# Two slots of an attention pipeline issued as one round on TensorE

## What was changed

Two consecutive slots become one round. TensorE issues both score tiles, then the first two maximum tiles of the two slots, then the scratch work of both slots, then the two PV blocks; where the two slots have more than two maximum tiles (group 1 alone), the rest stands between the PV blocks. The slots of group 1 that hold two maximum tiles move from 5, 6, 7 to 3, 5, 7. The programs of ScalarE and VectorE go on slot by slot.

```diff
-MAX_TWICE_1 = (5, 6, 7)
+MAX_TWICE_1 = (3, 5, 7)
...
             def body(b, g):
                 n = b * GROUPS + g
-                for s in range(SLOTS):
-                    score_tile(n, g, s)
-                    for what, arg, u in uses_at(b, g, s):
-                        scratch_work(b, g, what, arg, u)
-                    for m, tile in max_tiles(b, g, s):
-                        max_tile(m, tile)
+
+                def pv(s):
                     hd = s // NT - 1
                     if hd >= 0:
                         pv_tile(n * HG + hd, g, hd, s % NT)
                     else:
                         pv_tile(n * HG - 1, (g + 3) % GROUPS, HG - 1, s % NT)
+
+                for first in range(0, SLOTS, 2):
+                    both = (first, first + 1)
+                    for s in both:
+                        score_tile(n, g, s)
+                    tiles = [tile for s in both for tile in max_tiles(b, g, s)]
+                    for m, tile in tiles[0:2]:
+                        max_tile(m, tile)
+                    for s in both:
+                        for what, arg, u in uses_at(b, g, s):
+                            scratch_work(b, g, what, arg, u)
+                    pv(first)
+                    for m, tile in tiles[2:]:
+                        max_tile(m, tile)
+                    pv(first + 1)
```

## The computation

```python
xn = layernorm(x)
q, k, v = xn @ Wq.T, xn @ Wk.T, xn @ Wv.T          # 16, 4, 4 heads of 64
q, k = rope(rms_norm(q)), rope(rms_norm(k))        # all tokens but the first are turned
attn = softmax(q @ k.T) ; a = (attn @ v) @ Wo.T
h = xn
for blk in range(3):                               # quantised weights + low-rank part
    y = gelu(layernorm(linear(h, 2*blk)) * g + b)
    h = linear(y, 2*blk + 1) + h
out = x + a + h
```

## The kernel as it stood

| | |
|---|---|
| time, median of 3 | 574.14 us |
| profiled execution | 573.66 us, span 571.9 us |
| busy share | TensorE 96%, its weight loads 85%, VectorE 67%, ScalarE 56%, GpSimd 50% |
| granted TensorE clock, mean | 0.994 of full speed |
| chain that ended last | TensorE 92%, VectorE 4%, ScalarE 1%, DMA 1% |
| of the chain: PV L768, score L754 and L755, maximum L709, turns L682 | 37%, 13% and 10%, 10%, 7% |
| one exponential (L546), one maximum reduction (L975) | 596 ns, 687 ns |

### Profiler output for the unedited kernel

How to read it: one execution, slowest core, us unless ns; L and a number is a source line. 1 busy time by engine, 2 the same in 40 slices (tenths; PEclk the granted TensorE clock), 3 DMA queues, 4 the chain that set the end, 5 groups by cost and what they waited for, 6 DMA issues and landing times.

```text
span 571.9 us, 9719 instructions
## 1 busy us (share of the span) xinstructions
PE 550.5 (96%) x3690; PEld 487.2 (85%) x3690; DVE 386.0 (67%) x778; ACT 319.3 (56%) x623; POOL 283.6 (50%) x171
## 2 busy tenths in 40 slices
PE   3899899999999999999999999999999999999995
PEld 2567799898989989898899989899899989889894
DVE  6996799667767676767666587676657777665322
ACT  4657467565565746556554645757454664736341
POOL 4797928648184563817457381845638283000000
PEclk9989999999999999999999999999999999999998
DMA  7111110000010000100001000100001000100000
GB/s 207 23 52 37 56 38 2 20 19 20 20 38 20 0 20 20 38 20 20 19 1 38 20 20 19 38 20 1 20 19 39 19 20 20 18 21 1 20 1 18
DMA packets 11151, 15.25 MB, mean 27 GB/s; under 512 B 1409, under 2 KB 8353, under 8 KB 11105
## 3 DMA queue, kind: packets, MB, share of 16 engines
q1 hardware_dynamic: 11104, 14.63, 11.1%
HBM read 5.05 MB, written 1.05 MB: 11 GB/s over the span
## 4 chain that ended last, share of the span: by engine, by line
PE 92%; DVE 4%; ACT 1%; DMA 1%; issue 1%; SPq 0%; DVEq 0%
PE pv_ps L768 37%; PE score_ps L754 13%; PE score_ps L755 10%; PE max_ps L709 10%; PE scratch_ps L682 7%; PE scratch_ps L885 2%; PE scratch_ps L896 2%; PE scratch_ps L688 2%; PE scratch_ps L690 2%; PE scratch_ps L689 2%; PE scratch_ps L789 1%; PE scratch_ps L791 1%; PE scratch_ps L790 1%; DMA xn_t<-w_proj 1%; PE max_ps L717 1%; DVE neg_max L975 1%
## 5 line engine op out<-in xcount | busy, mean ns | idle before, releaser
L768 PEld LDWEIGHTS pv_ps<-v_one,probs 128*128 128x128 f32 x2048 | 267.3, 191 | 17.1 <-issue 4.2
L546 ACT ACTIVATE probs<-score_ps 128x512 f32<-128x512 f32 x256 | 152.7, 596 | 220.8 <-PE score_ps L755 220.4
L975 DVE TENSOR_REDUCE neg_max<-max_ps 128x1 f32<-128x512 f32 x256 | 174.3, 687 | 128.8 <-PE max_ps L709 124.1
L768 PE MATMUL pv_ps<-v_one,probs 128*128 128x65 f32 x2048 | 256.1, 268 | 0.0
L754 PE MATMUL score_ps<-q_split,k_hi 128*128 128x512 f32 x256 | 122.5, 478 | 0.0
L709 PE MATMUL max_ps<-k_hi,q_split 128*128 128x512 f32 x237 | 107.6, 459 | 0.0
L755 PE MATMUL score_ps<-q_hi,k_lo 65*128 65x512 f32 x256 | 101.4, 396 | 0.0
L453 POOL TENSOR_TENSOR rotated<-raw 128x1280 f32<-128x1280 f32 x12 | 27.9, 2322 | 99.1 <-ACT v_one L512 99.1
L461 POOL TENSOR_TENSOR rms_rs<-sum_eps,minus_half 128x20 f32<-128x20 f32 x15 | 53.1, 3543 | 1.2
L709 PEld LDWEIGHTS max_ps<-k_hi,q_split 128*128 128x128 f32 x237 | 44.5, 189 | 9.0 <-issue 3.1
L968 DVE TENSOR_TENSOR q_split<-scratch_ps,q_hi 64x512 fp32r<-64x512 f32 x62 | 42.8, 690 | 11.1 <-ACT q_hi L526 10.5
(11 more groups left out here) (117 smaller groups left out, 648.6 us busy)
## 6 DMA issues: line engine op xcount, KB each, us to landing
q_split<-q_hi SPq DMA_DIRECT2D x32, 256.0 KB, 3.0
out_tok<-x SPq DMA_DIRECT2D x5, 256.0 KB, 3.3
out<-out_tok SPq DMA_DIRECT2D x4, 256.0 KB, 3.8
xn_t<-w_proj SPq DMA_DIRECT2D x1, 576.0 KB, 6.9
h<-x SPq DMA_DIRECT2D x2, 256.0 KB, 3.5
o_tok<-wo SPq DMA_DIRECT2D x1, 512.0 KB, 3.5
q_hi<-max_row SPq DMA_DIRECT2D x31, 4.0 KB
o_tok<-qweights SPq DMA_DIRECT2D x1, 384.0 KB, 5.2
```

The costliest lines, as they stand in the source:

```text
L546: nc.scalar.activation(probs[s // NT % 2][:, s % NT, :], score_ps[s % 2][:], ACT.Exp).then_inc(exp_done, 1)
L768: last = nc.tensor.matmul(pv_ps[hd % 2][:, c * 65:(c + 1) * 65], probs[hd % 2][:, kc, c * P:(c + 1) * P], v_one[slot][:, kc, :], start=(kc ...
L975: nc.vector.tensor_reduce(neg_max[slot][:, s:s + 1], max_ps[s % 2][:], AX.X, ALU.max, negate=True).then_inc(max_done, 1)
```

## On the chip

New time over old: 1.0573, so slower.

The changed kernel takes 608.9 us (602.41 to 627.86), 1.0573 times the time before (95% interval 1.0518 to 1.0628): slower, where 560 us was forecast. Of its four executions the one of 627.86 us was slow, at a clock of 0.946, and the ratio leaves it out. The profiled execution took 610.59 us, its span is 608.8 us against 571.9, its mean granted clock 0.974 against 0.994.

A forecast was written before the change was run, and what follows sets the result against it. The prediction took TensorE to bound the kernel where the change acts: 574 us less 21 us saved plus 6 us of new waits gives 559, stated as 560 us, with a range of 550 to 573.

The forecast's parts named there:

- TensorE sets the pace, so the order matters through steps and new waits: Whole kernel: TensorE is 92% of the chain of waits, so order counts only through matmul start-to-start times and new waits.
- The saving of 21 us, 0.085 us for each return from f32 to fp32r work: TensorE: fewer PV-to-score returns save 10 us, maximum tiles ahead of scratch work 12 us, one added return costs 1 us.
- The projection's wait of 0.4 us in 14 groups, 6 us: Two turns back to back: the second projection waits 0.4 us for its bank to be emptied, in some 14 groups, 6 us.
- The scores and PV blocks keep a round of slack: TensorE's score tiles and PV blocks: a round of slack remains, so no added wait was counted for them.
- The way to slower that the forecast named: Scratch-work bursts and paired maxima make TensorE wait 0.3 us in each of 120 rounds: 36 us back, 589 us; slower 0.09.

## Looking back

### Why the prediction was wrong

**Main cause.** Joining slots 10 and 11 brings the score tile of slot 11 about 1.5 us forward on TensorE. It needs the PSUM bank (TensorE's output buffer) of slot 9, and ScalarE empties that bank late, since between the exponentials of slots 8 and 9 it does a gelu (0.78 us) with a table load on either side (1.28 us each). Before, the exponential ended 0.36 us ahead of need; now the score tile starts about 1.2 us late in each of the 12 groups with a feed-forward block. Joining only these two slots in the old kernel costs 1.28 us in every such group (586.69 us against 574.07). Moving only the exponential of slot 9 ahead of the gelu in the new kernel takes the loss of these rounds from 25.1 us to nothing and the time from 608.9 to 583.2 us. The 25.1 us are 12 waits of 1.28 us, 15.4 us, and about 10 us of half clock behind six of them. Joining slots 8 and 9 alone, where the gelu stands, costs nothing (573.92 us).

The Trainium skill, "ScalarE activation tables: per-element evaluation and per-set limits", section "What a function is on this engine", says that two functions of different sets lie one table load of 1283 ns apart; the trace agrees, with 1.28 us on either side of the gelu.

**TensorE sets the pace, so the order matters through steps and new waits: right.** Before, TensorE was 92% of the chain. Of the 36.9 us by which the span grew, 36.7 lie between group 1 and group 14: 25.1 in the round of slots 10 and 11, 8.7 in that of slots 4 and 5, and 2.6 in four rounds with a smaller new wait (three at a feed-forward matmul, one at a maximum tile). So nearly all of it is new waits of TensorE and the half clock behind some of them.

**The saving of 21 us, 0.085 us for each return from f32 to fp32r work: this step failed.** A return is a step from plain f32 matmuls to a single-pass fp32r one. The long step behind f32 work (0.32 us instead of 0.23) was counted, and the short ones ahead of it were not (0.03 us from the last turn to the maximum tile, where turns stand 0.109 us apart; 0.08 us from the last PV matmul to the score tile, where PV matmuls stand 0.11 apart). Two PV blocks run together lose one pair of short steps, the 0.08 us at the end of a block and the 0.06 us between its first two matmuls. In the new order, in the round of slots 2 and 3, which has eight turns, the scores and maxima are faster by 0.08 and 0.16 us, the turns and PV blocks slower by 0.17 and 0.10. That round takes 4.07 us, the two slots took 4.06. With the two large waits removed (slot 9's exponential ahead of the gelu on ScalarE, slots 4 and 5 in the old order on TensorE), no round from group 2 on was more than 0.01 us shorter than before. The saving was nil.

**The projection's wait of 0.4 us in 14 groups, 6 us: right in kind, somewhat small.** The rounds that hold it lose 0.7 to 0.8 us in 12 groups, 8.7 us in sum. The wait is that of the second projection in the round of slots 4 and 5 for the split of the second turn, as forecast. With these two slots put back in the old order and slot 9's exponential ahead of the gelu, the loss falls to 0.05 us or less in ten of the twelve groups; with the exponential moved alone it stays at 8.6 us.

**"The scores and PV blocks keep a round of slack": this step failed, and it decided the sign.** For most slots it holds. For slot 11 the tile two back is slot 9, whose exponential stands behind the gelu; the sum put this wait at nothing, and it cost 15.4 us, 25.1 with the half clock behind it. The way to slower that the forecast named, 0.3 us of wait in each of the 120 rounds, is not what came: most rounds have no new wait, 24 have one that costs 0.7 to 1.3 us, and four others lose 0.5 to 1.1 us.

**The clock.** The prediction had no term for it. In the profiled execution of the new kernel the granted clock fell to its lower level behind six of the twelve pauses, which cost about 10 us. With eight matmuls of no use put into each pause it stayed at 1.00 from group 1 to the last score tiles, and the time was 601.31 us. That the filling keeps it up rests on one profiled execution of each kernel, and one execution of the new kernel without it took 602.41 us at a mean of 0.993. A pause alone is not enough: with only slots 10 and 11 joined in the old kernel, the score tile was just as late twelve times and the clock stayed at 1.00. What else it takes was not settled.

### What to carry to other kernels

Before two slots are joined on one engine, take for each bank the slack between its release and its next use, in the slot with the worst releaser: here 0.36 us behind a gelu between two table loads, against 1.5 us by which the tile was moved forward. A step that looks long behind another kind of work is a cost only if the steps on both sides, summed over a whole slot, are longer too. Where one engine's program holds two kinds of work, the work that releases a bank belongs ahead of the slow one, if it does not need its result: here that took the kernel from 608.9 to 583.2 us.

### What was not expected of the hardware

Matmul starts shift at a change from f32 to fp32r work: the first fp32r matmul is recorded 0.03 us behind the last turn, where turns stand 0.109 us apart, and the next one 0.32 us behind it, where 0.23 is the rule. In a PV block the first step is short too, 0.06 us where 0.11 is the rule, behind fp32r work and behind turns alike. Joined runs of f32 matmuls have fewer short steps and so give the difference back: sixteen PV matmuls take 1.70 us, twice eight take 1.60.

Twelve pauses of 1.2 us left the clock at 1.00 in the old kernel with slots 10 and 11 joined, while in the profiled execution of the changed kernel, which also waits about 0.5 us at a projection in 12 groups, it fell behind six of twelve, each time for 1.6 us of loss. No run shows whether the projection's wait is the reason.
